# Short alternatives inside an expert's block, and a new order of work in an attention slot

**Trace summary.** How to read it: one execution, slowest core, us unless ns; L and a number is a source line. 1 busy time by engine, 2 the same in 40 slices (tenths; PEclk the granted TensorE clock), 3 DMA queues, 4 the chain that set the end, 5 groups by cost and what they waited for, 6 DMA issues and landing times.

```text
span 2527.0 us, 41508 instructions; the slowest of 8 cores (2481.8 to 2527.0 us)
## 1 busy us (share of the span) xinstructions
PE 2262.4 (90%) x14499; PEld 1310.4 (52%) x14656; DVE 1055.5 (42%) x2142; ACT 710.4 (28%) x1332; POOL 323.8 (13%) x539
## 2 busy tenths in 40 slices
PE   5898999888997999989899999799599879989997
PEld 4555555455544655455444466356256534455443
DVE  5656665666556655555551222021011202111367
ACT  3444442345415553334312102021021202111000
POOL 1111110021101110011111010111011111110331
PEclk8999999999998999999899999899799989989999
DMA  6979887687747876686689698989988696995998
GB/s 101 186 165 214 173 167 176 173 158 128 129 137 172 146 128 119 206 167 121 116 243 225 155 234 159 182 180 178 232 154 176 141 189 144 202 214 119 221 302 320
DMA packets 110734, 445.42 MB, mean 176 GB/s; under 512 B 12416, under 2 KB 12432, under 8 KB 100368
## 3 DMA queue, kind: packets, MB, share of 16 engines
q0 software_dynamic: 76640, 278.47, 62.7%
q1 hardware_dynamic: 33840, 163.59, 18.3%
HBM read 577.84 MB, written 109.05 MB: 272 GB/s over the span
## 4 chain that ended last, share of the span: by engine, by line
PE 67%; DVE 9%; DMA 9%; issue 9%; ACT 5%; DVEq 1%; POOL 0%; ACTq 0%; SPq 0%; POOLq 0%
PE ps L717 24%; PE ps L752 13%; PE ps L446 10%; PE ps L454 7%; PE ps L420 6%; PE ps L431 5%; DVE FW L1101 3%; DMA out<-acc 2%; PE ps L644 1%; DMA gg<-eo,idx 1%; DMA xb<-x_own 1%; DVE Tt L1154 1%; DMA xp<-x_own 1%; DMA out<-y 1%; DMA acc<-y1d 1%
## 5 line engine op out<-in xcount | busy, mean ns | idle before, releaser
L717 PE MATMUL ps<-xg,wr 128*128 128x320 bf16 (+3 forms) x3066 | 488.7, 323 | 80.0 <-issue 76.7
L717 PEld LDWEIGHTS ps<-xg,wr 128*128 128x128 bf16 x3072 | 302.6, 99 | 265.1 <-issue 90.2
L431 PE MATMUL ps<-xT,wq 128*128 128x512 bf16 x978 | 254.7, 402 | 16.3 <-DVE lg L1185 9.8
L1414 DVE TENSOR_TENSOR gb<-sil,ps 128x320 bf16<-128x320 bf16 (+3 forms) x96 | 51.6, 538 | 507.7 <-PE ps L717 507.7
L1580 POOL DMA_DIRECT2D wr<-w_t x240 | 128.0, 546 | 958.2 <-PE ps L717 582.8
L752 PE MATMUL ps<-wr,gb 128*128 128x512 bf16 (+2 forms) x1128 | 247.5, 379 | 3.4 <-issue 1.3
L446 PE MATMUL ps<-wv,xT 128*128 128x256 bf16 x2048 | 232.0, 275 | 3.5 <-ACT xT L808 2.0
L420 PE MATMUL ps<-xT,wk 128*128 128x512 bf16 x983 | 224.4, 380 | 8.7 <-DVE qt L1166 5.0
L454 PE MATMUL ps<-wo,ob 128*128 128x512 bf16 x996 | 225.1, 381 | 2.8 <-issue 0.4
L1025 ACT ACTIVATE sil<-ps 128x320 bf16<-128x320 f32 (+3 forms) x128 | 64.8, 507 | 545.2 <-PE ps L717 535.2
L446 PEld LDWEIGHTS ps<-wv,xT 128*128 128x128 bf16 x2048 | 199.6, 99 | 29.0 <-issue 4.2
(11 more groups left out here) (159 smaller groups left out, 2427.7 us busy)
## 6 DMA issues: line engine op xcount, KB each, us to landing
wr<-w_t POOLq DMA_DIRECT2D x240, 512.0 KB, 19.5
wv<-wv_t POOLq DMA_DIRECT2D x64, 512.0 KB, 8.7
wk<-wk_t POOLq DMA_DIRECT2D x64, 512.0 KB, 10.1
wq<-wq_t POOLq DMA_DIRECT2D x64, 512.0 KB, 7.4
xs<-x2T SPq DMA_DIRECT2D x40, 512.0 KB, 15.0
y1d<-y SPq DMA_DIRECT2D x20, 1024.0 KB, 5.5
xst<-xs SPq DMA_DIRECT2D x40, 512.0 KB, 18.9
eo<-eos SPq DMA_DIRECT2D x40, 512.0 KB, 4.2
```

Of the source, the lines that this page charges most:

```text
L431: ins = t.matmul(self.ps[:, b, :], self.wq[i % 2][:, k * 128:(k + 1) * 128], self.xT[q % 2][:, k, :], start=(k == 0), stop=(k == 15))
L717: ins = t.matmul(self.ps[:, bk, 0:w], self.wr[c % NRING][:, k * 128:(k + 1) * 128], rhs, start=(k == 0), stop=(k == 15))
L1414: v.tensor_tensor(dst, self.sil[n // step % 2][:, 0:w], self.ps[:, self.bank[1, b, ic, s, f], 0:w], OP.mult).then_inc(self.v_g, step)
```

**Starting point.**

| | before |
|---|---|
| median of 3 runs | 2540.66 us (2531.3 to 2705.84) |
| profiled execution | 2528.58 us; span of its slowest core, core 2: 2527.0 us |
| spans of the 8 cores | 2481.8 to 2527.0 us |
| granted TensorE clock, by core | 0.959 to 0.969 of full speed |
| TensorE busy | 2262.4 us, 90% |
| VectorE / ScalarE / GpSimd busy | 42% / 28% / 13% |
| chain that ended last | TensorE 67%, VectorE 9%, DMA 9%, "issue" 9%, ScalarE 5% |
| expert hidden products (L717, gathered rows) | 488.7 us busy in 3066; 80.0 us idle before them, 76.7 of it "issue" |
| instruction queues (q8, q14) | 2.56 MB in 156 packets, 0.80 MB in 98 |

**Computes.**

```python
# attention, on h = layernorm(x), chunks of 64 tokens
q = silu(h @ Wq.T);  f = sigmoid(h @ Wk.T);  log_f = log_sigmoid(f);  v = h @ Wv.T
A = cumsum(log_f);   k = 1 - exp(log_f)
q_dec = q * exp(A);  k_dec = k * exp(-A)
o = tril(q_dec @ k_dec.T) @ v + q_dec @ S
S = exp(A_last) * S + (k * exp(A_last - A)).T @ v
x = x + rmsnorm(o) @ Wo.T
# experts, on xf = layernorm(x)
weights, idx = top_k(softmax(xf @ gate_w.T), 2)
g  = silu(xf @ w1[e].T) * (xf @ w3[e].T);  eo = g @ w2[e].T
y  = sum of eo[e] * weight over the two chosen experts
z  = silu(xf @ ws1.T) * (xf @ ws3.T) @ ws2.T
x = x + y + z
```

**Patch.** The four forms of an expert's block go. Each hidden product now has a first part of 256 columns for every expert and a second part of 256, 304 or 384 columns, chosen by an `If` around its 16 matmuls (`pe_tail`); ScalarE and VectorE always treat 256 + 384 columns, and have no `If`. The fifth tile of the output product is made or stands in for itself with one small matmul, in an `If` of its own, as before. In slots 31 to 79 the first half of the next query product stands between the transposes and the scores, `pe_ss` stands elsewhere in slots below 31, VectorE's mask comes after the gates, and the routing of left tiles is split: rank and copy of the gate's logits early in the slot, the rest at its end. In the last slot, 15 of 16 matmuls of three output products are made ahead of the last head's output. Two scatters of a group move by one slot.

```diff
-BLOCKS += [(e, CAP // 128, [(0, CAP // 2), (CAP // 2, CAP // 2)]) for e in range(NX)]
+BLOCKS += [(e, CAP // 128, [(0, 256), (256, CAP - 256)]) for e in range(NX)]
-FORMS = [((0, 480),), ((0, 512),), ((0, 272), (272, 272)), ((0, 320), (320, 320))]
-FTILES = (4, 4, 5, 5)
+WIDTHS = (256, 304, CAP - 256)
...
-    def pe_wo(self, t, q, tt, dg):
-        b = self.take(t, ("wo", q, tt, dg), (self.v_y1, wo_count(q, tt, dg)))
-        for f in range(16):
+    def pe_wo(self, t, q, tt, dg, f0=0, f1=16):
+        if f0 == 0:
+            t.wait_ge(self.d_wo, 256)
+            t.wait_ge(self.a_sq, 16 * (q - 1) + f1)
+            self.take(t, ("wo", q, tt, dg), (self.v_y1, wo_count(q, tt, dg)))
+        b = self.bank["wo", q, tt, dg]
+        for f in range(f0, f1):
...
         for tt in range(4):
             for dg in range(4):
-                self.pe_wo(t, q, tt, dg)
+                self.pe_wo(t, q, tt, dg, 15 if (q, tt) == (4, 0) and dg < 3 else 0)
...
             if g > 31:
                 self.pe_o(t, g - 1)
+            if g == NG - 1:
+                self.pe_wo(t, 4, 0, 0, 0, 15)
             self.pe_kt(t, g)
-            self.pe_sc(t, g)
+            if g == 31:
+                self.pe_ss(t, 29)
+            if q >= 2 and 1 <= h <= 3:
+                self.pe_left(t, q - 1, h, self.take)
             if h in (2, 5, 8, 11) and q < 4:
                 self.pe_ln(t, q + 1, h // 3, self.xb)
-            if q >= 2 and 1 <= h <= 3:
-                self.pe_left(t, q - 1, h, self.take)
             if g + 1 < NG:
                 self.pe_q(t, g + 1, 0)
+            self.pe_sc(t, g)
+            if g == NG - 1:
+                self.pe_wo(t, 4, 0, 1, 0, 15)
             self.pe_u(t, g)
...
+        self.pe_wo(t, 4, 0, 2, 0, 15)
         self.pe_o(t, NG - 1)
...
-                with t.If(count[b - 1] > 512):
-                    with t.If(count[b - 1] > 544):
-                        self.pe_block(t, b, 3)
-                    with t.Else():
-                        self.pe_block(t, b, 2)
-                with t.Else():
-                    with t.If(count[b - 1] > 480):
-                        self.pe_block(t, b, 1)
-                    with t.Else():
-                        self.pe_block(t, b, 0)
+            self.pe_hidden(t, b, BLOCKS[b][2])
+            self.pe_down(t, b)
+                with t.If(count[b - 1] > 512):
+                    self.pe_fifth(t, b, True)
+                with t.Else():
+                    self.pe_fifth(t, b, False)
...
+                    if s and 0 < b < NB - 1:
+                        with t.If(self.count > 256 + WIDTHS[0]):
+                            with t.If(self.count > 256 + WIDTHS[1]):
+                                self.pe_tail(t, b, c, wh, bk, WIDTHS[2])
+                            with t.Else():
+                                self.pe_tail(t, b, c, wh, bk, WIDTHS[1])
+                        with t.Else():
+                            self.pe_tail(t, b, c, wh, bk, WIDTHS[0])
+                        continue
...
+    def pe_tail(self, t, b, c, wh, bk, w):
+        for k in range(16):
+            ins = t.matmul(self.ps[:, bk, 0:w], self.wr[c % NRING][:, k * 128:(k + 1) * 128],
+                           self.xg[(b - 1) % 2][:, k, 256:256 + w], start=(k == 0), stop=(k == 15))
+        ins.then_inc(self.t_u3 if wh else self.t_h, 1)
...
@@ def dve_program, slots 31 to 79
-            self.dve_mask(v, g)
+            if q >= 2 and 2 <= h <= 3:
+                self.dve_rank(v, 4 * (q - 2) + h)
+            if q >= 2 and 1 <= h <= 2:
+                self.dve_lg(v, 4 * (q - 2) + 1 + h)
             if g + 1 < NG:
                 self.dve_gates(v, g + 1)
-            if q >= 2 and 1 <= h <= 3:
-                self.dve_left(v, q - 1, h)
+            self.dve_mask(v, g)
             self.dve_state(v, g)
...
+            if q >= 2 and 1 <= h <= 3:
+                self.dve_left(v, q - 1, h)
```

More of the change, by code:

```diff
@@ L449, in pe_v @@
             ins.then_inc(self.t_v, 1)
-    def pe_wo(self, t, q, tt, dg):
-        b = self.take(t, ("wo", q, tt, dg), (self.v_y1, wo_count(q, tt, dg)))
-        for f in range(16):
+    def pe_wo(self, t, q, tt, dg, f0=0, f1=16):
[5 more added lines that the diff above has]
+        for f in range(f0, f1):
             ins = t.matmul(self.ps[:, b, :], self.ob[:, f, tt * 128:(tt + 1) * 128],
                            self.wo[:, f, dg * 512:(dg + 1) * 512], start=(f == 0), stop=(f == 15))
-        ins.then_inc(self.t_wo, 1)
+        if f1 == 16:
+            ins.then_inc(self.t_wo, 1)
     def pe_x2(self, t, n, take):
@@ L484, in pe_wo_block @@
         n0 = 4 * (q - 1)
-        t.wait_ge(self.d_wo, 256)
         t.wait_ge(self.d_cst, 32)
@@ L587, in pe_program @@
                 self.pe_kt(t, g)
+                if g > 1:
+                    self.pe_ss(t, g - 2)
                 self.pe_sc(t, g)
@@ L599, in pe_program @@
                 self.pe_u(t, g)
-                if g:
-                    self.pe_ss(t, g - 1)
             if g in VAT:
@@ L649, in pe_ffn @@
     def pe_ffn(self, t):
-        ps = self.ps
         nf = len(self.free)
@@ L656, in pe_ffn, with pe_hidden @@
         for b in range(NB):
+            if 0 < b < NB - 1:
+                self.count = count[b - 1]
+            self.pe_hidden(t, b, BLOCKS[b][2])
             if b == 0:
[L658 to L662, removed]
+                t.wait_ge(self.v_flag, 1)
+                count = [t.value_load(self.rows[0:1, e:e + 1]) for e in range(NX)]
+            if b < NX:
+                self.pe_xg(t, b)
+            self.pe_down(t, b)
+            if 0 < b < NB - 1:
+                mark = len(self.free8)
                 with t.If(count[b - 1] > 512):
-                    with t.If(count[b - 1] > 544):
-                        self.pe_block(t, b, 3)
-                    with t.Else():
-                        self.pe_block(t, b, 2)
+                    self.pe_fifth(t, b, True)
+                last = self.free8[mark:]
+                del self.free8[mark:]
                 with t.Else():
-                    with t.If(count[b - 1] > 480):
-                        self.pe_block(t, b, 1)
-                    with t.Else():
-                        self.pe_block(t, b, 0)
[L673 to L693, removed]
+                    self.pe_fifth(t, b, False)
+                self.free8[mark:] = last
+    def pe_hidden(self, t, b, splits):
         if 0 < b < NB - 1:
@@ L697, in pe_hidden @@
             t.wait_ge(self.v_xg, 5 * b)
-        step = 3 - len(splits)
         for ic in range(8):
@@ L703, in pe_hidden @@
                 for s, (off, w) in enumerate(splits):
-                    n = HN[b, ic, s] + step - 1
+                    n = HN[b, ic, s]
                     if b == 0 and ic == 0 and wh == 0:
@@ L708, in pe_hidden @@
                         t.wait_ge(self.d_s3x[s], 64)
-                    bk = self.take8(t, (wh, b, ic, s, f), (self.v_g, n) if wh else (self.a_sil, n))
+                    bk = self.take8(t, (wh, b, ic, s), (self.v_g, n) if wh else (self.a_sil, n))
+                    if s and 0 < b < NB - 1:
[7 more added lines that the diff above has]
+                        continue
                     for k in range(16):
@@ L716, in pe_hidden @@
                             rhs = self.s3x[s][:, :, k * 128:(k + 1) * 128]
-                        ins = t.matmul(self.ps[:, bk, 0:w], self.wr[c % NRING][:, k * 128:(k + 1) * 128],
-                                       rhs, start=(k == 0), stop=(k == 15))
-                    ins.then_inc(self.t_u3 if wh else self.t_h, step)
+                        ins = t.matmul(self.ps[:, bk, 0:w], self.wr[c % NRING][:, k * 128:(k + 1) * 128], rhs,
+                                       start=(k == 0), stop=(k == 15))
@@ L720, in pe_hidden @@
+                    ins.then_inc(self.t_u3 if wh else self.t_h, 1)
             if b == 0 and ic < 3:
                 self.pe_left(t, 4, ic + 1, self.take8)
-    def pe_down(self, t, b, rows, cols=1024):
+    def pe_tail(self, t, b, c, wh, bk, w):
+        for k in range(16):
+            ins = t.matmul(self.ps[:, bk, 0:w], self.wr[c % NRING][:, k * 128:(k + 1) * 128],
+                           self.xg[(b - 1) % 2][:, k, 256:256 + w], start=(k == 0), stop=(k == 15))
+        ins.then_inc(self.t_u3 if wh else self.t_h, 1)
@@ L725, in pe_down @@
+    def pe_down(self, t, b):
         nt, splits = BLOCKS[b][1], BLOCKS[b][2]
         t.wait_ge(self.v_g, HN[b, 7, len(splits) - 1])
-        for tt in range(nt):
+        for ic in range(8):
+            c = 24 * b + 16 + ic
+            t.wait_ge(self.d_wr[c % NRING], 16 * (c // NRING + 1))
+        for tt in range(4 if nt == 5 else nt):
             for dg in range(4):
[L729 to L754, removed]
@@ new lines, in pe_down, with pe_y @@
+                self.pe_y(t, b, tt, dg)
+    def pe_y(self, t, b, tt, dg):
+        n = YN[b, tt, dg]
+        if b == 0:
+            freed = (self.v_z, n)
+        elif b < NB - 1:
```

(116 more changed lines are left out.)

**Effect.** The edit saved 3.2% of the run time.

| | before | after |
|---|---|---|
| runs that count, us | 2531.3 to 2540.66 | 2447.6, 2454.7, 2459.6 |
| ratio after / before | | 0.9676, 95% interval 0.9629 to 0.9724 |
| profiled execution | 2528.58 us, slowest core 2: 2527.0 | 2459.59 us, slowest core 7: 2458.0 |
| spans of the 8 cores | 2481.8 to 2527.0 us | 2431.2 to 2458.0 us |
| TensorE busy, slowest core | 2262.4 us (90%) | 2264.5 us (92%) |

The change makes the kernel 3.2% faster.

The account below looks back on a forecast made before the run. TensorE, busy for 90% of the span, was taken to bound the core. The terms -76 + 3 + 17 - 12 - 5 gave -73 us, from 2541 to 2468 us, range 2435 to 2510.

Parts of the forecast that it names:

- The waits ahead of the blocks, predicted -76 us: TensorE, ahead of an expert block's first product: waits read as code fetched after far jumps, 76.4 us, nearly all removed.
- Columns +3 us: Experts' hidden products: 480 columns become 512, 6 us for three blocks; a 320 + 320 block gives back up to 80 columns.
- 128 choices +17 us: Experts' blocks: the short alternatives' jumps, and code fetched but not run, were estimated to add 17 us.
- The fear that three times the code in the way could not be fetched in time: Experts' blocks: each of 128 choices stalls 0.6 to 1 us, taking back 77 to 128 us, ending at 2530 to 2590 us.
- Attention, predicted -12 and -5 us: Half a query product ahead of the scores, -12 us over 49 slots; output products beside the last head and routing moved, -5.

**Why the prediction was right.**

**The main cause.** The time fell because TensorE no longer jumps over block-long variants of code. Before the change, every expert's block existed in four forms, and between one block's last product and the next one's first TensorE made up to four jumps over whole forms of 468 matmuls and more (256 hidden, 80 transposes, 128 and 4 of output), counted by the order of the branches in the program; behind them the profile has "issue" waits of up to 27.7 us. With the short alternatives alone, and all else as before, the kernel measured 0.9719 of the time before (2456.7 to 2464.3 us), and the eight experts' stage fell from 833.1 to 771.3 us. With the new order of work alone it measured 0.9906, and the stage stayed at 833.0 us.

Read over all eight cores, the "issue" waits account for nearly all of it. "End" is when the experts' stage ends; the waits include the one ahead of the first block. The changed kernel with never-run matmuls ahead of each block stands below.

| mean of 8 cores, us | end | "issue" waits in the stage |
|---|---|---|
| before | 2317 | 69.0 |
| new order of work alone | 2301 | 69.8 |
| short alternatives alone | 2254 | 8.2 |
| after | 2250 | 10.4 |
| after, one jump over 64 matmuls a block | 2242 | 14.4 |
| after, one jump over 768 | 2270 | 33.8 |
| after, one jump over 1536 | 2277 | 38.6 |
| after, three jumps over 512 each | 2396 | 156.4 |

These jumps are on TensorE alone, and they are enough to bring the waits back. Whether the forms on ScalarE and VectorE cost anything in the kernel before, no run isolates.

**What a far jump costs.** The kernel before shows it on its own, if the waits ahead of each block (with a second one within its first 22 matmuls) are sorted by how many jumps lie between the two blocks. Counted on all 8 cores, 56 changes of block:

| far jumps in a row | changes of block | wait ahead of the block, us |
|---|---|---|
| 0 | 6 | 0 |
| 1 | 10 | 0.3 to 4.5, one of 11.5 |
| 2 | 22 | 5.2 to 16.8, median 9.2 |
| 3 | 15 | 12.5 to 21.0, median 13.7 |
| 4 | 3 | 24.8 to 27.7 |

The kernel with the new order and the old forms repeats it, with medians of 0, 2.0, 10.3, 13.5 and 23.6 us. The changed kernel with 1536 never-run matmuls ahead of each block, behind three conditions, took 2606.7 us (ratio 1.0299), and 2484.0 us behind one; over the 64 blocks of all cores the wait ahead was 13.0 to 22.5 us (mean 17.4) with three jumps and 0 to 5.8 us (mean 2.3) with one. So a single jump shows 2 us on average, and each further one in a row 7 to 8 us. That the work still queued in TensorE hides part of the first is how I read it, and no run isolates it. With 64 matmuls jumped over, the experts' stage was no longer than without. The Trainium skill, "Runtime: NRT & Kernel Launch", section on instruction fetch mechanics, says that code comes in blocks of 16 KiB and that a taken branch whose target is outside of the pages at hand stalls for a fetch; the traces agree, with packets of 16.4 KB, about two more of them for each far jump, and a cost of only half a microsecond for the near one.

**The waits ahead of the blocks, predicted -76 us: right.** On core 2, where I had read 76.4 us, none is left ahead of a block, and the stage fell by 76.7 us in all (856.3 to 779.6); the hidden products took 3.3 us more (489.4 to 492.7 us, first product to first transpose, summed over eight blocks), so what lies between them fell by about 80 us. On the average core the stage fell by 53.6 us: core 2 had the worst sequence of forms (two changes with four jumps each), and the slowest core after is another one. The time of the kernel fell by 69 us between the profiled executions, though core 2 gained 79.5 us and core 7, now the slowest, 44.2 us.

**Columns +3 us and 128 choices +17 us: both wrong, and hidden by the clock.** I had counted 20 us for the new widths and the choices, and the hidden products of core 2 took 3.3 us more. The choices were not free, though. A block that nothing disturbs takes 52.0 us with 480 columns at full clock (estimate: 256 times the 0.203 us of the row below), 55.0 us with 512, 59.3 with 544 and 69.5 with 640 before; after, such a block takes 55.9, 61.0 or 69.5 us. Summed over core 2's eight blocks the widths alone save about 3 us (estimate: 478.8 to 476.1): three blocks of 480 columns cost 3.9 us more each, where I had 2.0, and two blocks of 640 columns with no more than 560 rows save 8.5 us each. Above these lengths stand 16.6 us after the change: 8.6 us of "issue" at the choices, a wait of 3.5 us for weights, one of 1.4 us for a free bank, and some 3 us in shorter gaps. So the choices cost about 12 us (estimate), against 17. Before the change 10.6 us stood above the same lengths, and nearly all of that was the clock. The fear that three times the code in the way could not be fetched in time (0.6 to 1 us at each choice) was unfounded.

**A term left out: the clock.** After a long wait TensorE began the next block at 1.2 GHz, the lower of its two levels. Behind the wait of 12.45 us, 14 products took 5.32 us (0.38 us each), and the next ones half of that each:

```profile
1603.17 49.16 PE L717 MATMUL ps<-xg,wr 128*128 128x480 bf16 x242 [0.31 <-issue]
```

Core 2 in two stretches before, up to the experts and in them, and the same after (us, busy us by engine, then granted clock, DMA share and GB/s):

```profile
0.00:1486.00 1486.00, 1325.37 (x8967) 784.28 (x9088) 820.35 (x1851) 555.99 (x1089) 173.79 (x302) 0.96 0.76 164
1486.00:2343.00 857.00, 768.04 (x4771) 450.52 (x4802) 130.55 (x212) 144.85 (x227) 105.16 (x200) 0.95 0.88 175
...
0.00:1468.00 1468.00, 1321.34 (x9088) 782.06 (x9089) 816.68 (x1850) 555.57 (x1089) 177.30 (x301) 0.98 0.81 166
1468.00:2248.00 780.00, 763.53 (x5828) 544.97 (x5826) 141.46 (x244) 134.32 (x243) 101.63 (x192) 1.00 0.99 191
```

By the trace's clock records, TensorE was busy at the lower level for 25.4 us of the experts' stage before and 7.8 us after (mean of the cores; 18.5 and 5.5 us on core 2). Work at that level takes about twice as long, so I estimate that the clock gave 9 of the 53.6 us that the stage gained on average. It came with the waits: each long one was followed by a stretch at the lower level.

**Attention, predicted -12 and -5 us: the sum close, by luck.** Half a query product ahead of the scores, and routing and output products moved, were to save 17 us of waits. Core 2 reached the experts 18.3 us earlier, the average core 13.9 us, but TensorE's waits up to there fell by only 7.6 us on core 2 (151.0 to 143.4) and by 4.5 us on average (148.4 to 143.9). The wait for the decayed query fell from 29.6 to 7.8 us and that for kd rose from 21.7 to 29.2 us, as said. Not seen were 21.3 us of waits for the squares in 16 slots before slot 31, which the move of `pe_ss` takes away, and new waits that eat up these gains: 13.0 us for the transposed keys, 12.5 us for the routing's selection, 10.3 us for its transposed rows. The step that failed here is the wait: it moved to other places instead of going. The clock made up for it: TensorE was busy at 1.2 GHz for 76.8 us of this stretch before and 64.8 us after (mean; 83.6 and 58.0 us on core 2), which I estimate at 6 us on average and 13 us on core 2. It goes with the order of work: 61.8 us with the new order alone, 81.1 us with the short alternatives alone. Why the new order keeps the clock up, no run shows.

**A second term left out: part is given back at the end.** The last output products take 76.4 instead of 71.1 us (mean), on core 2 81 instead of 64. There TensorE stands 10.4 us ahead of the first of them, which the profile calls "issue"; VectorE's last gated product, which they need, had ended just before (2366.33 + 1.28 = 2367.6 us, TensorE goes on at 2368.74). VectorE was late because it waits for the gathered rows. Its waits on core 2 from 2200 us on, after the change:

```profile
DVE acc L1415 <- DMA gg<-eo,idx: 29.8, 4, 11.7
...
DVE y L1415 <- DMA gg<-eo,idx: 16.6, 2, 16.1
```

and from 2300 us on, before it:

```profile
DVE acc L1397 <- DMA gg<-eo,idx: 10.8, 4, 5.3
...
DVE y L1397 <- DMA gg<-eo,idx: 5.8, 1, 5.8
```

46.4 us instead of 16.6; core 2 is an extreme, the mean of the cores is 40.7 instead of 28.4. The DMA engines carry the same bytes in less time: their share over core 2's experts' stage is 0.99 instead of 0.88 (191 and 175 GB/s), and a weight buffer takes 30.9 instead of 19.5 us to land on the slowest core. The first transfer waits of TensorE appear too (5.1 us on core 2, up to 13.5 on core 6, none before). This load can be only part of the reason: with three far jumps a block the stage is longer than before the change and a weight buffer lands in 12.6 us, and still the gathers cost 33.0 us and the last output products 73.4 us (means). No run moved the gathers alone.

The new order of work was worth 24 us on the kernel before and, by the ratios, only some 11 us on top of the short alternatives. There attention ends 12.8 us earlier, but the experts' stage is 8.2 us longer (779.5 against 771.3). That this comes from the order is not shown: with the same order and a jump over 64 matmuls a block it took 773.0 us, so single executions differ by as much.

**The total.** It came out at 2447.6 to 2459.6 us against 2468 predicted. For core 2 the sum was -73 us and the gain 79.5: up to the experts 18.3 (predicted 17), in them 76.7 (predicted 56, the waits less columns and choices), and 15.5 us given back behind them (predicted none). The cause and its size were right; that the total fits within some 15 us owes something to luck, since the clock and the end, both left out, pull in opposite ways.

**What to carry to other kernels.**

Put a run-time choice around few instructions, and not around a whole stage in several copies: here 128 choices around 16 matmuls each cost about 12 us in all (estimate) and a jump over 64 matmuls half a microsecond, while jumps over a block-long copy cost 2 us alone and 7 to 8 us for each further one in a row. "issue" time at the seam between blocks, growing with the number of jumps there, is the sign of it. When such waits on one engine go, ask what had used them: here the transfers lost their slack, and 12 us of waits for gathers and 9 us for weights came up (means), of which the last stage shows 5 us. And look at the granted clock: a wait can cost more than its length, since the work behind it may start at the lower level.

**What I had not expected of the hardware.**

- One far jump shows 0 to 5.8 us of wait and three in a row 13 to 22.5 us. Up to the end of the experts' stage, eight single jumps over 768 matmuls cost 20 us, over 1536 matmuls 27 us, and 24 jumps over 512 each cost 147 us (means of the cores).
- Code far ahead that is jumped over is not fetched: 768 never-run matmuls ahead of each of eight blocks add 15 packets (0.24 MB) to the instruction queue, and so do 1536. For 64 it is 4 packets.
- Short jumps cost little: 128 choices of up to three ways have 8.6 us of "issue" on core 2, and a jump over 64 matmuls ahead of each block adds 4 us (mean).
- After waits of 11 to 28 us TensorE began at the lower clock level: 0.38 instead of 0.20 us for a product of 480 columns.
